# Dense experts beside a Sinkhorn plan: iterations spread over 27 steps, tokens on partitions, a third of the products on GpSimd

### What does this kernel compute?

```python
logits = xf @ gate_W.T
la = -logits / 0.05
for _ in range(20):
    la = la - logsumexp(la, axis=-1, keepdims=True)   # over experts
    la = la - logsumexp(la, axis=-2, keepdims=True)   # over all 4096 tokens
pi = exp(la)
_, top_idx = top_k(pi, 2)
g = einsum('nd,efd->enf', xf, W_gate)
u = einsum('nd,efd->enf', xf, W_up)
y = einsum('enf,edf->end', silu(g) * u, W_down)       # every expert for every token
out = 0
for k in range(2):
    out = out + y[top_idx[:, k], n] * pi[:, k:k + 1]  # weights are columns 0 and 1 of pi
```

### Which lines change?

The 19 iterations have their column totals at given places in TensorE's sequence of 32 steps, in thirds of a step: the first at 3.35 steps, then every 1.37 steps, with 0.85 more after an absorption. Gate and up products have three PSUM banks each, and each has its own signal. The products of 12 steps are taken by GpSimd, which reads no PSUM here: ScalarE copies their up projection to SBUF first (`raised`). The down product has the hidden product as the stationary operand, in four pieces of 128 tokens, so its output has tokens on partitions and is not turned. The picking and all eight mixings come after the last iteration. The guard maximum is a transpose and a product with a diagonal on TensorE, with a reduction and a scaling on VectorE between. Row and column scales lie in PSUM.

```diff
-MIX_STEP = 23
 UP_EARLY = 2
-FIRST_STEP, PACE = 0, (1, 1)
+FIRST_TOTAL, PER_TOTAL, PER_ABSORB = 3.35, 1.37, 0.85
+BY_POOL, PICK_STEPS = 3, 4
...
-        self.row, self.row_log, self.row_scale = (sb(k, [P, NT]) for k in ("row", "row_log", "row_scale"))
-        self.col, self.col_max, self.col_log, self.col_scale = (sb(k, [P, E0]) for k in ("col", "col_max", "col_log", "col_scale"))
-        self.total = p.bank[7][:, 64:64 + E0]
-        self.S = {k: p.sem(f"plan_{k}") for k in ("row_shifted", "row_exped", "row_summed", "row_logged", "col_peaked", "col_maxed", "col_shifted",
+        self.row, self.col, self.peak8, self.diagonal = sb("row", [P, NT]), sb("col", [P, E0]), sb("peak8", [E0, 1]), sb("diagonal", [E0, E0])
+        small = lambda first, n: p.bank[7][:, first:first + n]
+        self.total, self.col_scale, self.col_max = (small(64 + i * E0, E0) for i in range(3))
+        self.row_max, self.row_scale = (small(128 + i * NT, NT) for i in range(2))
+        self.row_log, self.col_log = sb("row_log", [P, NT])[:], sb("col_log", [P, E0])[:]
+        self.turned = p.bank[7][0:E0, 256:256 + P]
+        self.S = {k: p.sem(f"plan_{k}") for k in ("row_shifted", "row_exped", "row_summed", "row_logged", "col_peaked", "col_turned", "col_spread", "col_maxed", "col_shifted",
                                                   "col_exped", "col_summed", "col_totaled", "col_logged", "dve", "closed", "logged", "absorbed", "opened")}
-        self.by_row = lambda x: x[:, :].unsqueeze(2).to_broadcast(shape)
-        self.by_col = lambda x: x[:, :].unsqueeze(1).to_broadcast(shape)
+        self.by_row = lambda x: x.unsqueeze(2).to_broadcast(shape)
...
+        self.at = [FIRST_TOTAL + PER_TOTAL * i + PER_ABSORB * sum(i >= int(n) for n in ends[:-1]) for i in range(self.iterations)]
...
-            c.link(v.tensor_reduce(self.row[:, :], la[:], AX, ALU.max))
-            v.tensor_tensor(la[:], la[:], self.by_row(self.row), ALU.subtract).then_inc(S["row_shifted"], 1)
+            c.link(v.tensor_reduce(self.row_max, la[:], AX, ALU.max))
+            v.tensor_tensor(la[:], la[:], self.by_row(self.row_max), ALU.subtract).then_inc(S["row_shifted"], 1)
...
+            dve.wait_ge(S["col_turned"], i + 1)
+            c.link(v.tensor_reduce(self.peak8[:, :], self.turned, AX, ALU.max))
+            v.tensor_scalar(self.diagonal[:, :], self.p.ident[0:E0, 0:E0], self.peak8[:, 0:1], 1.0 / SHARE, ALU.mult, ALU.mult).then_inc(S["col_spread"], 1)
...
-    def pool_maxima(self, pool):
+    def pe_maxima(self, pe):
+
+        t = self.nc.tensor
         for i in range(self.GUARDED):
-            pool.wait_ge(self.S["col_peaked"], i + 1)
-            self.nc.gpsimd.partition_all_reduce(self.col_max[:, :], self.col[:, :], P, RMAX).then_inc(self.S["col_maxed"], 1)
+            pe.wait_ge(self.S["col_peaked"], i + 1)
+            t.transpose(self.turned, self.col[:, :], self.p.ident[:, :]).then_inc(self.S["col_turned"], 1)
+            pe.wait_ge(self.S["col_spread"], i + 1)
+            t.matmul(self.col_max, self.p.share[0:E0, :], self.diagonal[:, :], start=True, stop=True).then_inc(self.S["col_maxed"], 1)
...
-            c.link(v.reciprocal(self.col_scale[:, :], self.total))
+            c.link(v.reciprocal(self.col_scale, self.total))
...
-        c.link(v.reciprocal(self.row_scale[:, :], self.row[:, :]))
+        c.link(v.reciprocal(self.row_scale, self.row[:, :]))
...
-    STEPS, RING, LAG, PAIRS_UP, Y = E0 * FC, 4, 3, 3, 6
-    silu, product = [sb(f"silu{i}", [P, T]) for i in range(2)], [sb(f"product{i}", [P, T]) for i in range(RING)]
-    yT, xn = p.Z[:].rearrange("p n d -> p (n d)").rearrange("p (e t) -> p e t", e=E0), p.x4
+    STEPS, RING, LAG, DEEP = E0 * FC, 4, 3, 3
+    GATE, UP, Y = (0, 1, 2), (3, 4, 5), 6
+    silu, product = [sb(f"silu{i}", [P, T]) for i in range(DEEP)], [sb(f"product{i}", [P, T]) for i in range(RING)]
+    raised = [sb(f"raised{i}", [P, T]) for i in range(2)]
+    y, xn = p.Z[:].rearrange("p (e t) d -> p e t d", e=E0), p.x4
     la, e = sb("la", [P, TT, E0]), sb("e", [P, TT, E0])
     tmp = {"first": [sb(f"first{k}", [P, TT, E0]) for k in range(TOP)], "place": sb("place", [P, TT, E0]), "starts": sb("starts", [P, TT, E0]),
            "row": sb("row", [P, TT])}
@@ -774,17 +787,21 @@
     parts = {"high": p.w1_high, "low": p.w1_low}
     gate, up = ({k: w[:, :, i, :] for k, w in parts.items()} for i in range(2))
     down = p.w1_raw[:, :, 2, :].rearrange("p e (c d) -> p e c d", c=FC)
-    S = {k: p.sem(f"{name}_{k}") for k in ("upped", "silued", "multiplied", "narrowed", "y_taken", "y_turned", "dve", "act",
+    S = {k: p.sem(f"{name}_{k}") for k in ("gated", "upped", "silued", "raised", "multiplied", "multiplied_by_pool", "narrowed", "y_taken", "dve", "act",
                                         "var", "guess", "normed", "x_turned", "x_high", "framed", "mixed")}
-    hooks = {}
-    if plan:
-        for i in range(plan.iterations):
-            hooks.setdefault(min(FIRST_STEP + i * PACE[0] // PACE[1], STEPS - 1), []).append(i)
-    TURN = 7
-
-    mix_at = {}
-    for i in range(E0):
-        mix_at.setdefault(max(MIX_STEP + i, (i + 1) * FC + LAG), []).append(i)
+
+    by_pool = [n for n in range(STEPS - 1) if n % BY_POOL == BY_POOL - 1 or n >= STEPS - PICK_STEPS]
+
+    def wait_product(eng, n):
+
+        if n in by_pool:
+            eng.wait_ge(S["multiplied_by_pool"], by_pool.index(n) + 1)
+        else:
+            eng.wait_ge(S["multiplied"], n + 1 - sum(m < n for m in by_pool))
+
+    totals = {}
+    for i, at in enumerate(plan.at if plan else ()):
+        totals.setdefault((int(at), int(at % 1 * 3)), []).append(i)
 
     with nc.Block() as block:
         @block.sync
@@ -795,56 +812,63 @@
 
         @block.tensor
         def _(pe):
+            def wide(matrix, o, n, done):
+
+                e, c = n // FC, n % FC
+                for i, (of_weight, of_token) in enumerate(SPLIT):
+                    last = nc.tensor.matmul(o[:, :], matrix[of_weight][:, e, c * P:(c + 1) * P], p.XT_parts[of_token][:, :],
+                                            start=(i == 0), stop=(i == len(SPLIT) - 1))
+                last.then_inc(S[done], 1)
+
+            def open_gate(n):
+
+                if plan and n % FC == 0:
+                    pe.wait_ge(p.w1_split, 2 * (n // FC) + 1)
+                if n >= DEEP:
+                    pe.wait_ge(S["silued"], n - DEEP + 1)
+                wide(gate, bank[GATE[n % DEEP]], n, "gated")
+
             def widen(n):
 
-                e, c, k = n // FC, n % FC, n % PAIRS_UP
-                if plan and c == 0:
-                    pe.wait_ge(p.w1_split, 2 * e + 2)
-                if n >= PAIRS_UP:
-                    pe.wait_ge(S["multiplied"], n - PAIRS_UP + 1)
-                for matrix, o in ((gate, bank[2 * k]), (up, bank[2 * k + 1])):
-                    for i, (of_weight, of_token) in enumerate(SPLIT):
-                        last = nc.tensor.matmul(o[:, :], matrix[of_weight][:, e, c * P:(c + 1) * P], p.XT_parts[of_token][:, :],
-                                                start=(i == 0), stop=(i == len(SPLIT) - 1))
-                last.then_inc(S["upped"], 1)
+                if plan and n % FC == 0:
+                    pe.wait_ge(p.w1_split, 2 * (n // FC) + 2)
+                if n - DEEP in by_pool:
+                    pe.wait_ge(S["raised"], by_pool.index(n - DEEP) + 1)
+                elif n >= DEEP:
+                    wait_product(pe, n - DEEP)
+                wide(up, bank[UP[n % DEEP]], n, "upped")
 
             def narrow(n):
 
                 e, c = n // FC, n % FC
-                pe.wait_ge(S["multiplied"], n + 1)
+                wait_product(pe, n)
                 if c == 0 and e:
                     pe.wait_ge(S["y_taken"], e)
-                nc.tensor.matmul(bank[Y][:, :], down[:, e, c, :], product[n % RING][:, :], start=(c == 0), stop=(c == FC - 1)).then_inc(S["narrowed"], 1)
-
-            def turn(e):
-
-                pe.wait_ge(S["y_taken"], e + 1)
-                if e:
-                    pe.wait_ge(S["mixed"], e)
-                elif plan:
-                    pe.wait_ge(plan.S["logged"], len(plan.SPANS))
                 for t in range(TT):
-                    last = nc.tensor.transpose(bank[TURN][:, t * P:(t + 1) * P], yT[:, e, t * P:(t + 1) * P], p.ident[:, :])
-                last.then_inc(S["y_turned"], 1)
+                    last = nc.tensor.matmul(bank[Y][:, t * P:(t + 1) * P], product[n % RING][:, t * P:(t + 1) * P], down[:, e, c, :],
+                                            start=(c == 0 and t == 0), stop=(c == FC - 1 and t == TT - 1))
+                last.then_inc(S["narrowed"], 1)
+
+            def add_up(n, part):
+                for i in totals.get((n, part), ()):
+                    plan.pe_total(pe, plan.GUARDED + i)
 
             for n in range(STEPS):
+                open_gate(n)
+                add_up(n, 0)
                 widen(n)
-                if plan and n == 1:
```

(155 more changed lines are left out.)

### What did one profiled run look like?

How to read it: one execution, slowest core, us unless ns; L and a number is a source line. 1 busy time by engine, 2 the same in 40 slices (tenths; PEclk the granted TensorE clock), 3 DMA queues, 4 the chain that set the end, 5 groups by cost and what they waited for, 6 DMA issues and landing times. The chain is left out here.

```text
span 336.9 us, 4277 instructions; the slowest of 8 cores (330.5 to 336.9 us)
## 1 busy us (share of the span) xinstructions
PE 268.4 (80%) x1413; PEld 178.0 (53%) x1413; DVE 223.4 (66%) x616; ACT 127.7 (38%) x242; POOL 65.8 (20%) x74
## 2 busy tenths in 40 slices
PE   8876898999966667878799999675887998976840
PEld 3343798988743434545457664343554555433440
DVE  2677244799983998989878654594896562035751
ACT  1298016444521324343453223220125457714310
POOL 2100006245700570000000000057432211100200
PEclk9999678999999699999999999997897999979795
DMA  6988994000000000000000000047667000000001
GB/s 181 316 168 228 252 330 169 2 0 3 0 0 1 0 2 1 0 0 0 2 0 2 0 2 0 1 105 162 140 158 173 17 2 4 1 2 0 0 1 37
DMA packets 15547, 20.74 MB, mean 62 GB/s; under 512 B 3584, under 2 KB 9744, under 8 KB 15520
## 3 DMA queue, kind: packets, MB, share of 16 engines
q1 hardware_dynamic: 14160, 18.98, 21.2%
q10 hardware_dynamic: 1360, 1.45, 1.8%
HBM read 13.80 MB, written 0.26 MB: 42 GB/s over the span
## 5 line engine op out<-in xcount | busy, mean ns | idle before, releaser
L90 PE MATMUL bank<-ballast 128*128 128x512 bf16 x146 | 37.9, 413 | 1.4 <-POOL ballast L173 1.4
L807 PE MATMUL bank<-XT_high,own_w_high 128*128 128x512 f32 x64 | 35.3, 552 | 3.2 <-PEq L157 3.2
L869 ACT ACTIVATE own_ffn_silu<-bank 128x512 f32<-128x512 f32 x32 | 18.7, 597 | 44.7 <-PE bank L807 44.7
L1330 DVE TENSOR_REDUCE own_la_latent_peak<-bank 128x1 f32<-128x512 f32 (+3 forms) x44 | 26.8, 637 | 12.0 <-PE bank L1177 11.5
L817 PE MATMUL bank<-own_ffn_product,own_w_raw 128*128 128x512 f32 x64 | 33.8, 614 | 0.1
L1289 ACT ACTIVATE own_la_prob<-bank 128x512 f32<-128x512 f32 (+1 forms) x44 | 23.2, 559 | 16.2 <-PE bank L1199 10.5
L930 DVE TENSOR_TENSOR own_ffn_product<-own_ffn_silu,bank 128x512 f32<-128x512 f32 x32 | 21.7, 682 | 11.4 <-DVE XB L917 5.7
L1174 PE MATMUL bank<-own_la_stack 96*128 96x512 f32 (+3 forms) x64 | 21.0, 403 | 7.3 <-DMA own_la_stack<-own_la_parts 5.5
L90 PEld LDWEIGHTS bank<-ballast 128*128 128x128 bf16 x146 | 15.2, 106 | 20.0 <-issue 6.9
L807 PE MATMUL bank<-XT_high,own_w_low 128*128 128x512 f32 x64 | 25.7, 401 | 0.0
L807 PE MATMUL bank<-XT_low,own_w_high 128*128 128x512 f32 x64 | 25.5, 399 | 0.0
(11 more groups left out here) (322 smaller groups left out, 580.1 us busy)
## 6 DMA issues: line engine op xcount, KB each, us to landing
own_w_raw<-in_ffn_w SPq DMA_DIRECT2D x8, 768.0 KB, 15.9
own_la_stack<-own_la_parts SPq DMA_DIRECT2D x20, 128.0 KB, 2.6
own_la_stack<-Z SPq DMA_DIRECT2D x20, 128.0 KB, 2.4
X<-in_x SPq DMA_DIRECT2D x8, 256.0 KB, 6.8
w_wqT<-in_wqT SPq DMA_DIRECT2D x1, 512.0 KB, 7.0
w_wk<-in_wk SPq DMA_DIRECT2D x1, 512.0 KB, 5.9
w_wv<-in_wv SPq DMA_DIRECT2D x1, 512.0 KB, 7.3
w_wo<-in_wo SPq DMA_DIRECT2D x1, 512.0 KB, 7.8
```

Source lines behind the costliest of these rows:

```text
L90: self.nc.tensor.matmul(bank[:, :], self.ballast[:, 0:P], self.ballast[:, :], start=True, stop=True)
L807: last = nc.tensor.matmul(o[:, :], matrix[of_weight][:, e, c * P:(c + 1) * P], p.XT_parts[of_token][:, :], start=(i == 0), stop=(i == len( ...
L869: a(silu[n % 2][:, :], bank[n % PAIRS_UP * 2][:, :], ACT.Silu).then_inc(S["silued"], 1)
L1330: v.tensor_reduce(peak[:, heads[0]:heads[0] + n, t], bank[banks[j % len(banks)]][:, 0:n * nk].rearrange("p (h k) -> p h k", h=n), AX, ALU. ...
```

### What were the times without the change?

| | before |
|---|---|
| time, median of 3 | 337.17 us (337.14 to 337.74) |
| profiled execution, span of its slowest core | 336.9 us |
| busy: PE, DVE, ACT, POOL | 80%, 66%, 38%, 20% |
| first to last instruction on the other cores | 330.5 to 335.3 us |
| VectorE scaling `plan_scaled<-plan_e,plan_row_scale`, alone | 0.43 us |
| the same at 113.37 us, while GpSimd works | 1.36 us |
| VectorE product (L930) at 115.29 us, one operand in PSUM | 0.68 us |
| GpSimd product of two 128x512 tiles (L183), mean | 1078 ns |

### What was expected?

VectorE's row and column sums were taken as the bound until 174.9 us. Sums ending near 173 us plus 4 us, then 15 us, put the mixing's end near 192 us, 18 us earlier: 337.2 - 18 = 319 us, range 313 to 326.

### Did it help?

The edit saved 2.9% of the run time.

The changed kernel takes 328.09 us (median; 326.62 to 328.52), beside 337.46 us of the kernel before on the same chip: ratio 0.971, 95% interval 0.9679 to 0.9741. The gain is 9.4 us, where 18 us were forecast, and the time lies above the forecast range.

A forecast was written before the change was run, and what follows sets the result against it.

The forecast's parts named there:

- letting 27 TensorE steps go by under the 19 Sinkhorn iterations, not 19: In the 19 iterations: 27 TensorE steps go by, not 19, while VectorE still has about 19 products in them.
- the earlier end was carried to the end of the kernel: End of mixing near 192 us, 18 us earlier, with all 18 us taken off the whole time of 337.2 us.
- The term for the coupled queues: In the iterations: two nearly equal loads on in-order queues wait for each other, and GpSimd's products may lengthen VectorE's operations; 4 us added.
- 66 us of work on VectorE and on TensorE: In the iterations: VectorE's work remains near 66 us; TensorE's 27 steps of 2.25 us and 19 totals of 0.24 us, about 66 us.
- The guard maximum on TensorE: Guarded iteration: four TensorE and VectorE operations, 1.2 us, replace most of the 3.28 us wait for GpSimd's maximum; gain 2 us.
- The choice and mixing: Behind the sums: last exponential and choice about 4.5 us, eight mixings of 1.2 us and one product, 15 us in all.
- GpSimd's products: In the iterations: they may lengthen VectorE's operations, but products with a PSUM operand stayed at 0.68 us and scales now come from PSUM.
- The down product in four pieces: In each TensorE step: costs what it did, as eight 128x128 f32 passes took 1.06 us beside 1.02 us.

### Why was the prediction wrong?

The direction was right and the size was not: 319 us with a range of 313 to 326 us, against 328.1 us, a gain of 9.4 us instead of 18 us.

- **What makes it faster.** The forecast said that letting 27 TensorE steps go by under the 19 Sinkhorn iterations, not 19, is the gain. This held, and it is the main cause of the measured outcome: with the iterations set back to one per step and all else changed, the changed stage took 107.0 us instead of 95.4 us, so the spread alone is worth 11.6 us, and that kernel took 336.3 us (one run). The kernel before needed 110.0 us for the stage; everything else in the change brings 3 us when it comes without the spread.
- **The step that failed most: the earlier end was carried to the end of the kernel.** The forecast took the 18 us by which the mixing should end earlier off the whole time, as if the code behind it kept its length. But that code became 3.3 us slower in the mean over the cores (128.6 us instead of 125.2 us). The change collects choice and mixing into 15 us of VectorE work, TensorE runs dry 5.4 us before the normalised rows arrive, and its granted clock falls to 0.50 for the transposes and projections that follow (0.63 us instead of 0.40 us for a projection's product). On ten of 16 cores the clock fell a second time, 40 us later, and that cost more: 129.2 us behind the mixing with both slow spells, 125.2 to 126.3 us with the first alone. With 42 filler products there instead of 20, nothing else changed, the clock stayed up on 13 of 16 cores until the projections were through and the second spell came on none, the code behind the mixing took 123.9 us in the mean, and the kernel 325.0 and 325.3 us in two measurements, which lies inside the forecast range. Why the second spell comes on some cores only stays open.
- **The term for the coupled queues was too small.** The forecast had 66 us of work on VectorE and on TensorE and 4 us for their waiting. VectorE's 19 products came as counted and its scalings became cheaper by 2.9 us (17.2 to 14.3 us), but the iterations took 71.6 us instead of 65.5 us, 6 us more where 4 us were allowed. The gaps between column sum and next step grew from 10.9 to 18.8 us. Before, each iteration had one product to cover the way to TensorE and back; now the 19 products come unevenly, seven iterations have none and wait 0.48 to 0.73 us each, seven have two, and each new group of iterations starts with a wait for ScalarE or TensorE. A full TensorE is a part of it only: with 6.2 us of its work left out the iterations gained 2.1 us.
- **The guard maximum on TensorE.** The wait for the maximum was to fall by 2 us. Between column maximum and subtraction it fell from 3.28 us to 1.78 us, and the whole guarded iteration was about 1 us shorter on most cores: one subtraction with both operands in SBUF grew to 0.94 us while GpSimd, which no longer computes the maximum first, was at its own subtractions.
- **The choice and mixing.** Forecast 15 us from the end of the sums, measured 15.2 us on every core.
- **GpSimd's products.** The forecast expected little contention because the scales lie in PSUM. Right: with the scales back in SBUF the iterations took 5.2 us longer.
- **The down product in four pieces.** Forecast at the old cost: eight passes take 1.05 us, and the old form took 1.02 us.

In the cores' means, 14.4 us from the stage less 3.3 us behind it is 11 us. The time itself, that of the slowest core, gained 9.4 us; in the profiled executions that core also began the stage at 101.1 us where the kernel before had 99.7 us, within the 95 to 101 us that the cores show in either kernel. Of the 9 us by which the forecast missed, about 3 us stand behind the mixing, 2 us in the waits of the iterations and 1 us in the guard; the rest lies in which core was slowest and in differences between executions, and no run takes it apart.

### What carries over to other kernels?

When a change takes TensorE work out of the end of a stage, look at what TensorE does until the next stage, and price that stage at the low clock as well; filler has to reach as far as the wait, and its length belongs to the schedule around it. When two engines exchange a small result in each iteration, the work that covers the exchange is worth more than its own duration suggests: 19 products in 19 iterations covered it when each iteration had one, and left seven waits of 0.48 to 0.73 us when they came unevenly. A small broadcast operand in PSUM kept VectorE free of GpSimd's SBUF reads (34 scalings in 14.3 us, beside 20.4 us with that operand in SBUF).

### What was not expected of the hardware?

The guard maximum now depends on TensorE's clock. It stands behind the 18 products of three steps, and where the clock was 0.50 at that moment the guarded iteration took 10.1 to 11.3 us instead of 8.6 us, on one to five of the eight cores in each execution with these 18 products. The timeline of VectorE on one such core, of the kernel with 42 filler products:

```profile
100.80 0.62 DVE L659 TENSOR_REDUCE plan_col<-la 128x8 f32<-128x256 f32 x1
104.90 0.28 DVE L661 TENSOR_REDUCE plan_peak<-bank 8x1 f32<-8x128 f32 x1 [3.49 <-PE bank L707]
```

There the wait is 3.49 us, longer than the 3.28 us of GpSimd's maximum that it replaced; on the core shown for the changed kernel it was 0.78 us. And the slow spell of the clock around 200 us was followed on 10 of 16 cores of the changed kernel by a second one some 40 us later. From the end of the mixing on, cores with both needed about 129.2 us, cores with the first alone 125.7 us in the mean, and the cores with 42 filler products 123.9 us: by these means about 2 us for the first and 3.5 us for the second. The first is not enough to bring the second: with the iterations back at one per step, or with the scales in SBUF, all 16 cores had a first spell behind the mixing and one had the second. Nor is it needed for a short one: in the kernel before, with the clock at 1.00 behind the mixing, three of eight cores had a slow spell between 251 and 259 us and took 3 us longer than the other five.
